# Two groups' attention results in one bank and one turn, and the work around the two openings and the finish reordered

### What is the reference?

```python
# x: 8 sequences x 512 tokens x 128, float32; 16 heads of 8
def _L0_ffn_ref(x, ...):
    x = x + _msa(_layernorm(x, ln1_w, ln1_b), w_qkv, w_proj)      # 16-head attention over 512 tokens
    x = x + _moe_mlp(_layernorm(x, ln2_w, ln2_b), gate_w, gate_b, w1, w2)  # top-1 of 8 experts, gelu, hidden 512
    return x
x = x + 0.5 * _L0_ffn_ref(_layernorm(x), ...)
x = x + _L0_attn_ref(_layernorm(x), w_q, w_k, w_v, w_o)           # rope, 4 KV heads
x = x + 0.5 * _L0_ffn_ref(_layernorm(x), ...)                     # same weights
```

### What was edited?

A pair of groups (even, odd) accumulates into one bank. V gets 27 columns for a pair: V of the even group and ones, nine zeros, V of the odd group and ones. An even group uses columns 0 to 17 as weights, an odd one columns 9 to 26, so that each adds zeros to the other's rows. The copy and the turn come once a pair; V's copy is two activations in place of one. The first opening takes the second sequence's norm and projections and the maxima of group 0, sends the first K from GpSimd's queue and clears only slot 0 of Q and K in the setup; V's ones and zeros move to the setup. The second opening takes the maxima of its group 0 among the experts' blocks. The finish adds half of Y to X ahead, and uses two queues for loads and stores.

```diff
-VCOLS = G * QT * J * V1
+VPAIR = 3 * V1
+VCOLS = QT * G // 2 * J * VPAIR
...
+            nc.gpsimd.memset(c.V[:, :], 1.0).then_inc(s.spread, 1)
+            nc.gpsimd.memset(cols(c.K, 0, KSLOT).bitcast(F32), -1.0)
+            pool.wait_ge(s.spread, 3)
+            nc.gpsimd.memset(c.V[:, :].rearrange("p (x e) -> p x e", e=VPAIR)[:, :, V1:2 * V1], 0.0)
...
-        for n, kt in SECOND if ahead else ():
+        for n, kt in SECOND:
             self.group(n, kt)
         self.maxima(0)
...
-        if kt == 2 and 1 <= n <= self.last:
+        if kt == 2 and 2 <= n <= self.last and n % 2 == 0:
             names += [("out", n - 1)]
...
-                    yield from pause(NBLK - RINGX)
+                    yield from pause(EARLY_AT + 16 - RINGX)
                     clear_rows(0)
...
+                odd = n % 2
                 for j in range(J):
-                    ins = nc.tensor.matmul(outp[32 * j:32 * j + V1, q], v4[:, n // G % VSLOTS, kt, n % G, j, :], prob[:, kt, j, q],
-                                           start=(kt == 0 and half == 0), stop=(kt == QT - 1 and half == 1))
+                    ins = nc.tensor.matmul(outp[32 * j:32 * j + 2 * V1, q],
+                                           v4[:, n // G % VSLOTS, kt, n % G // 2, j, V1 * odd:V1 * odd + 2 * V1], prob[:, kt, j, q],
+                                           start=(n % 2 == 0 and kt == 0 and half == 0), stop=(n % 2 == 1 and kt == QT - 1 and half == 1))
...
-                for n, kt in FIRST + (SECOND if label else ()):
+                for n, kt in FIRST + SECOND:
                     group(n, kt)
                     if label:
                         yield
+                loaded(0)
+                for qt in range(QT):
+                    maxima(0, qt)
+                    if label:
+                        yield
 
             def main():
                 if label:
                     pe.wait_ge(blocks.s.out_copied, HALVES * NBLK)
-                loaded(0)
-                for qt in range(QT):
-                    maxima(0, qt)
                 turn_max(0)
                 loaded(1)
                 for qt in range(QT):
                     maxima(1, qt)
-                    for n, kt in () if label else BETWEEN[qt]:
-                        group(n, kt)
...
-                        if kt == 0 and n:
+                        if kt == 0 and n and n % 2 == 0:
                             copy_out(n - 1)
...
+                nc.vector.reciprocal(rec, turned[:, :, :, HD:2 * V1:V1]).then_inc(s.recip, 1)
+                dve.wait_ge(s.recip, n // 2 + 1)
+                dst = outputs(n // G).rearrange("p t (g j d) -> p t g j d", g=G, j=J)
+                for odd in range(2):
+                    ins = nc.vector.tensor_tensor(dst[:, :, n % G - 1 + odd, :, :], turned[:, :, :, V1 * odd:V1 * odd + HD],
+                                                  rec[:, :, :, odd:odd + 1].broadcast_to((P, QT, J, HD)), ALU.mult)
...
     def vector(dve):
-        yield from pause(EARLY_AT)
+        for b in range(B):
+            x, y = cols(c.X, b * S, S), cols(c.Y, b * S, S)
+            nc.vector.scalar_tensor_tensor(out=x, in0=y, scalar=0.5, in1=x, op0=ALU.mult, op1=ALU.add).then_inc(s.halved, 1)
+            yield
...
-            nc.vector.tensor_tensor(n, n, y, ALU.add).then_inc(s.summed, 1)
-            dve.wait_ge(s.summed, b + 1)
             nc.vector.scalar_tensor_tensor(out=x, in0=n, scalar=0.5, in1=x, op0=ALU.mult, op1=ALU.add)\
                 .then_inc(s.combined, 1)
```

More of the change, by code:

```diff
@@ L204, in _ @@
                 nc.gpsimd.memset(prior(c, half, 0), 0.0)
-            nc.gpsimd.memset(c.empty[:, :, :], 0.0)
             nc.gpsimd.memset(c.rows[:, :, D:W], 0.0).then_inc(s.spread, 1)
@@ L208, in _ @@
             nc.gpsimd.iota(c.rows[:, :, D].bitcast(U32), pattern=[[P, NT]], base=0, channel_multiplier=1)
-            nc.gpsimd.iota(c.empty[:, :, D].bitcast(U32), pattern=[[P, 2 * E]], base=NT * P, channel_multiplier=1)
             nc.gpsimd.affine_select(out=c.ident[:, :], in_=c.ident[:, :], compare_op=ALU.not_equal, fill=1.0,
@@ L228, in _ @@
             nc.vector.memset(c.bank[7], 0.0)
+            nc.vector.memset(cols(c.Q, 0, KSLOT).bitcast(F32), 0.0)
             dve.wait_ge(s.spread, 2)
@@ L252, in later_loads @@
     loads += [
-        (c.sorted_x[(E + (E + 1) * half) * REGION:(E + (E + 1) * half) * REGION + E * P, :].rearrange("(u p) w -> p u w", p=P),
-         c.empty[:, E:2 * E, :]) for half in range(HALVES)]
-    loads += [
         (c.wqk_mid[:, :], a["w_qk_mid"]), (c.wqk_rot[:, :], a["w_qk_rot"]),
@@ L260, in later_loads, with spare_rows @@
     return loads
+def spare_rows(sp, c):
+    for half in range(HALVES):
+        at = (E + (E + 1) * half) * REGION
+        sp.dma_start(c.sorted_x[at:at + E * P, :].rearrange("(u p) w -> p u w", p=P), c.empty[:, :, :]).then_inc(c.spare, 16)
 def load_outputs(eng, c, b):
@@ L271, with __init__ @@
             "ks": "act", "v": "act", "a": "act", "proj": "act", "n": "act", "rank": "act"}
-BETWEEN = (((-4, 0),), ((-4, 2), (-3, 0), (-3, 2)), ((-2, 0),), ((-2, 2),))
 class Plan:
-    def __init__(self, kinds, ahead):
+    def __init__(self, kinds):
         self.kinds = kinds
@@ L291, in __init__ @@
             self.put([("max", 1, qt, j) for j in range(J)])
-            for n, kt in () if ahead else BETWEEN[qt]:
-                self.group(n, kt)
         for n in range(self.last):
@@ L386, in stream @@
 def stream(nc, c, ctx, a, label, kinds, past, blocks):
-    plan = Plan(kinds, label > 0)
+    plan = Plan(kinds)
     turns, last = plan.turns, plan.last
@@ L395, in stream @@
                  "scores probs pv out_copied links dve_links first_stored:2 var_ready std_ready normed renormed stats:2 moments:2 added combined roped hi lo:2 "
-                 "stored:2 choices onehot chosen located scattered:2 tabled table tails:2")
+                 "stored:2 k_first choices onehot chosen located scattered:2 tabled table tails:2")
         ring, scp = c.bank[0:RING], c.bank[RING:RING + EXPS]
@@ L400, in stream @@
         q4, k4 = (v[:, :].rearrange("p (s a n) -> p s a n", s=SLOTS, a=PAIRS) for v in (c.Q, c.K))
-        v4 = c.V[:, :].rearrange("p (b k g j e) -> p b k g j e", b=VSLOTS, k=QT, g=G, j=J)
+        v4 = c.V[:, :].rearrange("p (b k g j e) -> p b k g j e", b=VSLOTS, k=QT, g=G // 2, j=J)
         pairs = [[v[:, i * S:(i + 1) * S] for i in range(2)] for v in (c.full, c.hi, c.lo)]
@@ L405, in apart @@
         def apart(b):
-            return label > 0 and b == 1
+            return b == 1
         def full(b):
@@ L442, in stored @@
             size = (64, 32)[i]
-            if b == 1 or apart(b - 1):
+            if b in (1, 2):
                 eng.wait_ge(s.first_stored[i], size)
@@ L457, in straight @@
         def straight(eng, i, part):
-            dst, done = ((c.Q, s.q_loaded[0]), (c.K, s.k_loaded[0]))[i]
+            dst, done = ((c.Q, s.q_loaded[0]), (c.K, s.k_loaded[0] if label else s.k_first))[i]
             for tile in range(2):
@@ L555, in write_tails @@
             eng.wait_ge(s.tabled, half + 1)
+            eng.wait_ge(c.renamed, 1)
             for expert in experts:
@@ L605, in opening @@
                     sp.dma_start(c.zero_rows.rearrange("r (a n) -> (r a) n", n=KSLOT // 8), c.zero[:, :]).then_inc(c.zeroed, 16)
-                    sp.wait_ge(c.q_clear, 1)
-                    sp.wait_ge(c.k_clear, 1)
                 else:
@@ L616, in opening @@
                 yield from straight(sp, 0, 0)
-                for i in range(2):
+                for i in range(1 + label):
                     sp.wait_ge(s.lo[i], 1)
@@ L620, in opening @@
                 for i in range(2):
+                    sp.wait_ge(s.lo[i], 1)
                     yield from store(sp, i, 0, s.first_stored[i], (1,))
@@ L624, in main @@
                 later = later_loads(c, a) if label == 0 else []
+                if label == 0:
+                    sp.wait_ge(c.q_clear, 1)
+                    sp.wait_ge(c.k_clear, 1)
                 for n in range(1, 4):
@@ L638, in main @@
                             load_outputs(sp, c, b)
+                    if n == 1 and later:
+                        sp.wait_ge(c.empty_ready, 1)
+                        spare_rows(sp, c)
                     if n >= 1 and later:
@@ L728, in opening @@
                 if label == 0:
-                    nc.gpsimd.memset(c.K[:, :].bitcast(F32), -1.0).then_inc(c.k_clear, 1)
-                    nc.gpsimd.memset(c.V[:, :], 1.0).then_inc(c.v_clear, 1)
+                    whole_ready(pool, 1, 0)
+                    yield from straight(pool, 1, 0)
+                    pool.wait_ge(s.lo[1], 1)
+                    yield from straight(pool, 1, 1)
+                    nc.gpsimd.memset(cols(c.K, KSLOT, (SLOTS - 1) * KSLOT).bitcast(F32), -1.0).then_inc(c.k_clear, 1)
+                    for i in range(2):
+                        low_part(i, 1)
+                    link(nc.gpsimd.memset(c.empty[:, :, :], 0.0))
```

(123 more changed lines are left out.)

### What does the profiler show before the change?

The page is one execution under the profiler, slowest core; times in us unless marked ns, Lnnn a source line. Parts: engine busy times, 40 slices in busy tenths (PEclk is TensorE's granted clock), DMA queues, the critical chain, the costliest instruction groups (busy, mean ns, idle before and its releaser), DMA issues.

```text
span 1564.7 us, 35538 instructions
## 1 busy us (share of the span) xinstructions
PE 1406.8 (90%) x12228; PEld 687.4 (44%) x12228; DVE 1185.5 (76%) x1945; ACT 1124.5 (72%) x2148; POOL 639.8 (41%) x972
## 2 busy tenths in 40 slices
PE   2899999999999886999999999999999999999895
PEld 1333334333339773333333333333334343334885
DVE  5788888888855254888888888888888888894532
ACT  1478887788785452778888887888887878787553
POOL 2422344542226555333544453233324543213753
PEclk8699999999999986999999999999999999999998
DMA  4344333533102315323322333332333233211243
GB/s 119 95 111 114 103 100 108 132 94 95 47 26 60 105 49 154 96 77 93 94 80 68 98 95 101 93 82 67 93 94 82 73 99 99 60 38 37 72 113 104
DMA packets 101423, 137.60 MB, mean 88 GB/s; under 512 B 29664, under 2 KB 72032, under 8 KB 101248
## 3 DMA queue, kind: packets, MB, share of 16 engines
q1 hardware_dynamic: 70864, 85.82, 19.1%
q0 software_dynamic: 24000, 45.04, 12.0%
q10 hardware_dynamic: 6384, 4.47, 1.0%
HBM read 79.05 MB, written 53.51 MB: 85 GB/s over the span
## 4 chain that ended last, share of the span: by engine, by line
PE 55%; DVE 31%; issue 6%; POOL 2%; DMA 2%; SPq 2%; ACT 1%; DVEq 0%; ACTq 0%; POOLq 0%
DVE maxima L1210 26%; PE banks L851 14%; PE banks L839 11%; PE banks L823 11%; PE banks L878 3%; PE banks L1554 3%; PE banks L860 3%; PE banks L1563 3%; PE banks L904 1%; PE banks L885 1%; SPq L463 1%; POOL by_token L1537 1%; DVE stats L1287 1%; DVE split L1218 1%; POOL sorted_x L691 1%
## 5 line engine op out<-in xcount | busy, mean ns | idle before, releaser
L1210 DVE TENSOR_REDUCE maxima<-banks 128x2 f32<-128x1024 f32 x768 | 924.2, 1222 | 171.9 <-PE banks L823 166.8
L1181 ACT ACTIVATE work<-banks 128x512 f32<-128x512 f32 x1536 | 829.3, 597 | 149.2 <-PE banks L839 135.2
L823 PE MATMUL banks<-K,Q 64*128 64x512 f32 x1536 | 572.7, 463 | 56.3 <-DVE maxima L1210 36.4
L839 PE MATMUL banks<-Q,K 64*128 64x512 f32 x1536 | 567.7, 451 | 0.6
L851 PE MATMUL banks<-work,V 128*9 128x256 f32 x6144 | 476.8, 382 | 1.6 <-ACT work L1181 0.8
L823 PEld LDWEIGHTS banks<-K,Q 64*128 64x128 f32 x1536 | 229.9, 190 | 214.6 <-DVE maxima L1210 126.4
L839 PEld LDWEIGHTS banks<-Q,K 64*128 64x128 f32 x1536 | 229.3, 186 | 181.7 <-issue 137.4
L851 PEld LDWEIGHTS banks<-work,V 128*9 128x9 f32 x6144 | 91.5, 88 | 276.1 <-issue 204.5
L710 POOL TENSOR_TENSOR lo<-full,hi 128x512 fp32r<-128x512 f32 x42 | 53.7, 1278 | 251.7 <-ACT hi L1059 144.4
L1617 DVE COPY work<-w 128x512 f32 x88 | 43.7, 497 | 87.2 <-PE banks L1554 75.5
L1563 PE MATMUL banks<-w,work 128*128 x736 | 102.3, 284 | 2.5 <-issue 1.3
(11 more groups left out here) (187 smaller groups left out, 1331.8 us busy)
## 6 DMA issues: line engine op xcount, KB each, us to landing
Q<-q_scratch SPq DMA_DIRECT2D x188, 128.0 KB, 2.6
K<-k_scratch SPq DMA_DIRECT2D x376, 64.0 KB, 2.4
Q<-zero_rows SPq DMA_DIRECT2D x182, 64.0 KB, 2.2
q_scratch<-hi POOLq DMA_DIRECT2D x42, 256.0 KB, 4.7
q_scratch<-lo POOLq DMA_DIRECT2D x42, 256.0 KB, 6.8
k_scratch<-hi POOLq DMA_DIRECT2D x21, 256.0 KB, 4.6
k_scratch<-lo POOLq DMA_DIRECT2D x21, 256.0 KB, 6.8
work<-sorted_x SPq DMA_DIRECT2D x76, 66.0 KB, 1.9
```

Of the source, the lines that this page charges most:

```text
L823: fill(nc.tensor.matmul(bank, q4[parts(j), n % SLOTS, j // 2, qt * P:(qt + 1) * P], k4[parts(j), n % SLOTS, j // 2, :], start=True, stop=T ...
L839: nc.tensor.matmul(scp[x % EXPS][:, :], k4[parts(j), n % SLOTS, j // 2, kt * P:(kt + 1) * P], q4[parts(j), n % SLOTS, j // 2, :], start=Tr ...
L1181: nc.scalar.activation(prob[:, kt, j ^ 1, :], scp[x % EXPS][:, :], ACT.Exp, scale=SCALE).then_inc(s.probs, 1)
L1210: nc.vector.tensor_reduce(c.maxima[:, at:at + 9:8], c.banks[:, k * S:(k + 2) * S].rearrange("p (m n) -> p m n", m=2), AX.X, ALU.max).then_ ...
```

### How fast was the old version?

| what | value |
|---|---|
| median time | 1563.21 us |
| profiled execution: time / span | 1566.45 us / 1564.7 us |
| PE busy | 1406.8 us (90%) |
| DVE busy | 1185.5 us (76%) |
| ACT busy | 1124.5 us (72%) |
| POOL busy | 639.8 us (41%) |
| chain that ended last | PE 55%, DVE 31%, issue 6% |
| L1210, maxima (DVE) | 924.2 us busy, x768 |
| L860, turning `outT` (PE) | 62.8 us busy, x384 |
| L1038, `copy_out` (ACT) | median 605 ns, x96 |
| weight load of `weigh` (9 columns) / of the row turn (32 columns) | median 89 ns / 94 ns |
| PE busy in 40 to 60 us, granted clock | 14.05 us, 0.50 |
| PE busy in 600 to 620 us, granted clock | 8.70 us, 0.54 |

### What happened to the run time?

Faster: a run takes 1.4% less time than it did.

The changed kernel takes 1541.87 us, median of 4 runs (1540.60 to 1544.99). The ratio to the kernel before is 0.9863, with a 95% interval of 0.9844 to 0.9881: 21 us less, about half of what was forecast. The profiled execution took 1544.99 us with a span of 1543.3 us.

A forecast was written before the change was run, and what follows sets the result against it. TensorE, busy almost all the time, was taken to bound the streams, with VectorE's maxima close behind. Gains of 20 + 10 + 8 + 3 = 41 us from 1563.2 gave 1522 us, range 1502 to 1546.

The forecast's parts named there:

- The turns: In the streams, pairing removes 48 of 96 turns of 0.49 us on TensorE: 20 us taken, at most 24.
- the lower bound of 12 us: In the streams, at least about 12 us go where VectorE sets the pace, losing one 0.24 us reciprocal a pair.
- The wider weights: Weight loads in the streams: nearly free, since 9 and 32 columns take 89 and 94 ns beside the matmuls.
- The first opening: First maxima to stream 1's first row turn: about 20 us instead of 30; 10 us gain taken, memsets costing nearly 2.
- Its way to the slower side: Weights cost 15 us, turns give only 10, moved maxima delay experts 5: about 1573 us; chance of slower 0.04.
- The second opening: Between the streams, first maxima (12.4 us of chain) move among the experts' blocks, possibly holding these up: 8 us gain.
- The finish: At the kernel's end, four of eight 0.69 us additions go and loads and stores use two queues: 3 us gain.

### Why was the prediction right about the direction and the time's range, and half wrong about the gain?

The main cause of the gain is the halving of the turns. With wide V and a turn for each group the kernel took 1562.4 us, and with the turns halved on top of that 1541.9; the streams shortened by 21.4 us in the traces. The reordering of both openings and the finish gave about 12 us, shown by the kernel with the pairing undone (1554.2 us), of the 21 forecast. The wide V took about 8 to 9 of the sum back. By ratios to the kernel before: 12 us for the reordering, less 9 for the wide V, 19 for the turns, about 21 in all; the reordering's share is uncertain by some 4 us. So the pairing as a whole, turns less wide V, gave about 10 us where 20 were forecast. That the time still lies in the forecast range of 1502 to 1546 us is owed to the range's width: every gain but the turns' came out smaller than forecast, and the upper end is only 4 us away.

- **The turns, forecast as 20 us out of at most 24: right.** Each of the 48 turns saved gave 0.45 to 0.51 us by three traces with the changed streams, and TensorE spends 0.49 us on one. The time came off the one half step that held the turn, 2.67 us before it went and 2.19 us after. So TensorE's pace decided; the lower bound of 12 us, by VectorE's reciprocal alone, did not apply.
- **The wider weights, forecast as nearly free: wrong, and the first step that failed.** It was argued that loads of 9 and 32 columns take 89 and 94 ns and run beside the matmuls. The load of 18 columns takes 96 ns, and a plain half step (from one run of eight `weigh` matmuls to the next) takes 1.218 us in place of 1.210, although its eight loads do run beside matmuls. With the layout of V and its copies alone made wide, each group keeping its own turn, the kernel took 8.2 us more: 3.6 us in the streams, 1.5 us in the setup's memsets, and some 3 us in stretches where no cause was found. The memsets alone the prediction had priced, at nearly 2 us within the first opening; for the weights it took the small load for no cost at all. Its way to the slower side had priced them at 15 us.
- **The first opening, forecast as 10 us: too large, the second step that failed.** The stretch gave 3.5 us. Of this 2.1 us come from the start: the first maxima began at 32.34 us in place of 34.45, although the setup's memsets cost 1.6 us (VectorE's first statistics start at 7.42 us, 5.79 before). The 10 us were to come from the work behind, in which two rounds of maxima, once the projections between them were moved ahead, should take 20 us in place of 30. They took 28.5, for two reasons. TensorE waited 4.4 us for group 1's Q and K: with the projections, the second sequence's stores had moved ahead too, from 59.5 to 29.9 us, and ran beside the stores that these loads wait for. With the second sequence's low parts and stores held back, that wait is gone, stream 1 started 4.0 us sooner and the kernel took 1537.3 us, which shows the cause. But even then the two rounds took 24.6 us, so that 20 was too low by itself.
- **The second opening, forecast as 8 us: 4.3 us.** The first maxima, 12.4 us of the chain before, went among the experts' blocks. These ended 2.5 us later, as the prediction feared, and the next round again waited for data from DRAM, TensorE for 5.0 us. The chain of the changed kernel:

```profile
583.86 16.58 DMA k_scratch<-hi
...
601.73 2.43 DMA K<-k_scratch
604.16 0.09 issue
604.25 0.81 PE banks L844 x2
```

  The maxima of group 0 had ended by 597.3 us, and those of group 1 began at 604.25, with the landing of K. Whether the stores of the next sequence delay this one too is not shown.
- **The finish, forecast as 3 us: about 1 at most.** With the old finish put back alone, the kernel took 1541.3 us, the same time. In the traces it is 15.8 to 16.1 us from the start of the last matmul to the end with the new finish, and 17.0 with the old. The end waits for loads from DRAM, of which the last took 5.0 us to land, and four additions of 0.69 us behind them were little of it.

What stays open is the stretch behind the streams. It took 126.1 to 131.8 us in single executions of kernels with nearly the same work there; in the changed kernel's profile 3.3 us more than before. With the old finish it took 130.8 us, so the finish's new order is not the cause. The granted clock fell for longer when the last scores had ended: the three windows of 4 us that begin at about the same point, just before the experts' blocks, show 1.00, 0.57 and 1.00 before and 0.85, 0.50 and 0.80 after (0.50 is the 1.2 GHz level), and the first block ended 1.0 us later. But with the pairing undone the first block ended just as late, 10.0 us after the stream, and the stretch was the shortest of all, so this can't be more than a part.

### What carries over to other kernels?

An operation that stands between two stages of a full engine can be shared by two groups if their results fit side by side in one bank; here each one saved gave back about its whole time. Price the zeros that this needs too: in the loads of the weights and in the memsets that lay them down at the start; here the wider V took back 8 to 9 us of the 19 that the turns gave. When work is moved ahead, its stores move ahead with it: look what they will run beside, and keep later data's stores out of the way of the store that the next round waits for.

### What did the runs show of the hardware that had not been expected?

A load of 18 columns (128 rows, float32) took 96 ns on average, one of 9 columns in the kernel before 88, and one of 32 columns in another place of either kernel 94. So the load doesn't follow the columns alone. The Trainium skill, in "TensorE: Matmul & The Clock Gate", section "LDWEIGHTS (loading the stationary operand)", gives columns divided by 1.2 in ns. Nine more columns would be an estimated 7.5 ns by that page, and between 9 and 18 columns the traces agree; the durations themselves and the 32 columns do not, and there the traces decide.

A single 256 KB store took 12 us to land while others of the next sequence were on their way, where GpSimd's stores of that size in the streams took 4.5 to 6.8 us in the median. With the others held back, the load that waits for it started at 35.33 us in place of 42.18.
